# Row sums of attention by small transfers instead of TensorE products, with the stacking transfers cut into six pieces

### What does this kernel compute?

```python
h = take(table, tokens)                       # 8 x 1024 x 192
# attention, 12 heads of 16 channels
q, k, v = (split_heads(layernorm(h) @ W.T) for W in (Wq, Wk, Wv))
scores = q @ k.T * 16 ** -0.5
scores = where(causal, scores, -inf)
out = softmax(scores) @ v                     # the row sum of exp is divided out
h = h + merge_heads(out) @ Wo.T
h = h + ffn(layernorm(h))                     # channel attention, then top 2 of 8 experts
```

### What does the change do?

SyncE's queue takes over the way of the row sums. SUMS is now a transfer from the four sum rows of `on` to a tile of 128 x 16; RECIP inverts it on VectorE; BACK is a transfer to four rows of 512; SPREAD is four transfers that repeat each row over the 16 partitions of its head; NORM multiplies on VectorE from SBUF. The slots are later than before, and the NORM of a first unit half now falls into slot 19 of the second, that of a second half into slot 2 of the next unit's second half. The 12 stacking transfers of a unit, before in one job at slot 9 of the first half, are six jobs of two: at slots 11, 13 and 15 of the first half and 1, 5 and 9 of the second.

```diff
-    BANKED = {"QK": "prep", "V": "prep", "XT": "prep", "SHIFT": "side", "SUMS": "side", "NORM": "side", "OUT": "side"}
+    BANKED = {"QK": "prep", "V": "prep", "XT": "prep", "SHIFT": "side", "OUT": "side"}
...
-                         (9, "STACK", dict(g=prep))]
+                         *((11 + 2 * s, "STACK", dict(g=prep, s=s)) for s in range(3))]
             if g > 0 or outs:
-                side += [(6, "SUMS", dict(g=(g - 1) % G, half=1)), (9, "SPREAD", {}), (12, "NORM", dict(g=(g - 1) % G, half=1))]
+                side += [(6, "SUMS", dict(g=(g - 1) % G, half=1)), (10, "RECIP", {}), (10, "BACK", {}), (14, "SPREAD", {})]
...
-            side += [(6, "SUMS", dict(g=g, half=0)), (9, "SPREAD", {})]
+            side += [(6, "SUMS", dict(g=g, half=0)), (11, "RECIP", {}), (11, "BACK", {}), (15, "SPREAD", {})]
+            if g > 0 or outs:
+                side.append((2, "NORM", dict(g=(g - 1) % G, half=1)))
...
-            side.append((12, "NORM", dict(g=g, half=0)))
+            side.append((19, "NORM", dict(g=g, half=0)))
             if prep is not None:
                 side.append((28 if g == 1 else 4, "VALUES", dict(g=prep)))
+                side += [(1 + 4 * (s - 3), "STACK", dict(g=prep, s=s)) for s in range(3, SLOTS)]
...
-                side += [(17 + 6 * i, "OUT", dict(pair=i, late=False)) for i in range(2)]
+                side += [(22 + 5 * i, "OUT", dict(pair=i, late=False)) for i in range(2)]
...
@@ SyncE @@
-                            wait(sp, stacked, before("STACK", w, STACK_DMAS))
-
-                            sp.wait_ge(part3_done, before("QK", w))
-                            for s in range(SLOTS):
-                                for dst, which, row in ((qs, Q_PARTS[s], 0), (ks, K_PARTS[s], P // 2)):
-                                    sp.dma_start(dst[DH * s:DH * (s + 1), w["g"], :, :],
-                                                 part[which][row:row + P // 2, w["g"] % 2, :]).then_inc(stacked, 16)
+                            s = w["s"]
+                            if s == 0:
+                                wait(sp, stacked, before("STACK", w, STACK_DMAS // SLOTS))
+                                sp.wait_ge(part3_done, before("QK", w))
+                            for dst, which, row in ((qs, Q_PARTS[s], 0), (ks, K_PARTS[s], P // 2)):
+                                sp.dma_start(dst[DH * s:DH * (s + 1), w["g"], :, :],
+                                             part[which][row:row + P // 2, w["g"] % 2, :]).then_inc(stacked, 16)
...
+                        if kind == "SUMS":
+
+                            sp.wait_ge(o_evacuated, before("EVAC", w, 1, 1))
+                            wait(sp, rsum_done, before("RECIP", w))
+                            sp.dma_start(sums[:, :], on[DH:P:32, w["g"], half_of(w)].rearrange("p (j e) -> p j e", j=32)).then_inc(sums_in, 16)
+                        if kind == "BACK":
+
+                            sp.wait_ge(rsum_done, before("RECIP", w))
+                            wait(sp, sums_spread, before("SPREAD", w, 16 * GROUP))
+                            sp.dma_start(rsum_row[:, :].rearrange("p (j e) -> p j e", j=32), rsum[:, :]).then_inc(rsum_back, 16)
+                        if kind == "SPREAD":
+
+                            sp.wait_ge(rsum_back, before("BACK", w, 16))
+                            wait(sp, normed, before("NORM", w))
+                            for h in range(GROUP):
+                                sp.dma_start(rsum_b[32 * h:32 * h + DH, :],
+                                             rsum_row[h:h + 1, :].unsqueeze(1).to_broadcast([1, DH, HALF])).then_inc(sums_spread, 16)
@@ ScalarE @@
-                        if kind == "SPREAD":
-
-                            act.wait_ge(side_drained, before("side", w, 1, 1))
-                            act.activation(rsum_b[:, :, :, :], rsum[:, :].rearrange("p (t h) -> p t h", h=GROUP)
-                                           .unsqueeze(3).to_broadcast([P, 4, GROUP, 32]), ACT.Copy).then_inc(sums_spread, 1)
@@ VectorE @@
-                        if kind == "SUMS":
-                            dve.wait_ge(side_filled, before("side", w, 1, 1))
-                            dve.reciprocal(rsum[:, :], side_ps[:, 0:4 * GROUP]).then_inc(side_drained, 1)
+                        if kind == "RECIP":
+                            dve.wait_ge(sums_in, before("SUMS", w, 16))
+                            wait(dve, rsum_back, before("BACK", w, 16))
+                            apart(dve)
+                            dve.reciprocal(rsum[:, :], sums[:, :]).then_inc(rsum_done, 1)
                         if kind == "NORM":
-                            dve.wait_ge(side_filled, before("side", w, 1, 1))
-                            dve.tensor_tensor(on[:, w["g"], half_of(w)], on[:, w["g"], half_of(w)], side_ps[:, :],
-                                              ALU.mult).then_inc(side_drained, 1)
+                            dve.wait_ge(sums_spread, before("SPREAD", w, 16 * GROUP))
+                            dve.tensor_tensor(on[:, w["g"], half_of(w)], on[:, w["g"], half_of(w)], rsum_b[:, :],
+                                              ALU.mult).then_inc(normed, 1)
@@ TensorE @@
-                        if kind in ("SHIFT", "SUMS", "NORM", "OUT"):
+                        if kind in ("SHIFT", "OUT"):
                             pe.wait_ge(side_drained, before("side", w, 1, 1))
...
-                        if kind == "SUMS":
-
-                            pe.wait_ge(o_evacuated, before("EVAC", w, 1, 1))
-                            for t in range(4):
-                                ins = pe.matmul(side_ps[:, GROUP * t:GROUP * (t + 1)], on[:, w["g"], HALF * w["half"] + P * t:HALF * w["half"] + P * (t + 1)],
-                                                pick[:, :], start=True, stop=True)
-                            ins.then_inc(side_filled, 1)
-                        if kind == "NORM":
-
-                            pe.wait_ge(sums_spread, before("NORM", w, 1, 1))
-                            for t in range(4):
-                                ins = transpose(side_ps[:, P * t:P * (t + 1)],
-                                                rsum_b[:, t, :, :].rearrange("p h c -> p (h c)"), ident[:, :])
-                            ins.then_inc(side_filled, 1)
                         if kind == "OUT":
+                            pe.wait_ge(normed, before("NORM", w))
```

More of the change, by code:

```diff
@@ L166, in tail_order @@
     o.add("SUMS", g=G - 1, half=1)
+    o.add("RECIP")
+    o.add("BACK")
     o.add("SPREAD")
@@ L206, in head_order @@
             o.add("PART", g=g, half=i)
-        o.add("STACK", g=g)
+        for s in range(SLOTS):
+            o.add("STACK", g=g, s=s)
         if g == 0:
@@ L376, in build @@
             identb = sb("identb", [P, P], bf16)
-            pick = sb("pick", [P, GROUP], f32)
-            rsum = sb("rsum", [P, 4 * GROUP], f32)
-            rsum_b = sb("rsum_b", [P, 4, GROUP, 32], f32)
+            sums = sb("sums", [P, HALF // 32], f32)
+            rsum = sb("rsum", [P, HALF // 32], f32)
+            rsum_row = sb("rsum_row", [GROUP, HALF], f32)
+            rsum_b = sb("rsum_b", [P, HALF], f32)
             on = sb("on", [P, G, N], f32)
@@ L408, in build @@
             side_drained = sem("side_drained")
+            sums_in = sem("sums_in")
+            rsum_done = sem("rsum_done")
+            rsum_back = sem("rsum_back")
             sums_spread = sem("sums_spread")
+            normed = sem("normed")
             shifted = sem("shifted")
@@ L487, in _ @@
                 pool.memset(identb[:, :], 0.0).then_inc(const_pool, 1)
-                pool.memset(pick[:, :], 0.0).then_inc(const_pool, 1)
+                pool.memset(rsum_b[:, :], 0.0).then_inc(const_pool, 1)
                 pool.memset(mask[:, :], 0.0).then_inc(const_pool, 1)
@@ L494, in _ @@
                                        pattern=[[-1, P]], channel_multiplier=1).then_inc(const_pool, 1)
-                pool.affine_select(out=pick[:, :], in_=pick[:, :], compare_op=ALU.not_equal, fill=1.0, base=-DH,
-                                   pattern=[[-32, GROUP]], channel_multiplier=1).then_inc(const_pool, 1)
                 pool.affine_select(out=mask[:, HALF - P:HALF], in_=mask[:, HALF - P:HALF], compare_op=ALU.is_ge,
@@ L559, in work @@
                         if kind == "QK":
-                            wait(act, stacked, before("STACK", w, STACK_DMAS, -STACK_DMAS * (w["g"] % 2)))
+                            wait(act, stacked, before("STACK", w, STACK_DMAS // SLOTS, -STACK_DMAS * (w["g"] % 2)))
                             act.wait_ge(prep_filled, before("prep", w, 1, 1))
@@ L605, in _ @@
                 dve.wait_ge(const_dve, 4)
-                dve.wait_ge(const_pool, 9)
+                dve.wait_ge(const_pool, 8)
                 dve.wait_ge(weights_in, 16 * 3)
@@ L612, in work @@
                 def work(order, before, b):
```

(4 more changed lines are left out.)

### Where does the old version spend its time?

How to read it: one execution, slowest core, us unless ns; L and a number is a source line. 1 busy time by engine, 2 the same in 40 slices (tenths; PEclk the granted TensorE clock), 3 DMA queues, 4 the chain that set the end, 5 groups by cost and what they waited for, 6 DMA issues and landing times. The chain is left out here.

```text
span 1938.2 us, 29844 instructions
## 1 busy us (share of the span) xinstructions
PE 1720.1 (89%) x10110; PEld 1084.2 (56%) x10110; DVE 1121.5 (58%) x3271; ACT 895.0 (46%) x1921; POOL 448.0 (23%) x443
## 2 busy tenths in 40 slices
PE   3789999999999999999999968988599999999990
PEld 2234444444444444444443247887489999999990
DVE  4777777777777777777777336666432322333207
ACT  1166566666665665565666514223233433333320
POOL 4354312212212112122221122221012210222105
PEclk9699899999999998998999779999699999999995
DMA  3455322222234222222232000000222211222004
GB/s 61 65 84 80 56 34 34 34 34 34 36 49 49 35 34 34 34 34 34 34 40 28 1 14 1 1 1 1 70 62 62 62 30 31 61 61 62 1 1 130
DMA packets 59257, 77.88 MB, mean 40 GB/s; under 512 B 10386, under 2 KB 35348, under 8 KB 59124
## 3 DMA queue, kind: packets, MB, share of 16 engines
q1 hardware_dynamic: 56052, 69.92, 22.0%
q0 software_dynamic: 3072, 6.30, 1.6%
HBM read 31.75 MB, written 6.29 MB: 20 GB/s over the span
## 5 line engine op out<-in xcount | busy, mean ns | idle before, releaser
L584 ACT ACTIVATE prob<-score_ps 128x512 f32<-128x512 f32 (+3 forms) x1152 | 528.0, 489 | 397.7 <-PE score_ps L742 381.9
L651 DVE CUSTOM_DVE_ANT_0 max_ps<-max_ps,mask 128x128 f32<-128x128 f32 (+3 forms) x768 | 369.6, 501 | 95.4 <-PE max_ps L725 92.9
L742 PE MATMUL score_ps<-qs,ks 98*128 98x512 bf16 (+3 forms) x1152 | 382.9, 341 | 39.2 <-ACT prob L584 25.6
L725 PE MATMUL max_ps<-ks,qs 96*128 96x512 bf16 (+3 forms) x1152 | 382.1, 340 | 25.5 <-DMA ks<-part 10.4
L655 DVE TENSOR_REDUCE maxima<-max_ps 128x1 f32<-128x512 f32 x384 | 264.0, 688 | 109.4 <-PE max_ps L725 108.9
L742 PEld LDWEIGHTS score_ps<-qs,ks 98*128 98x128 bf16 x1152 | 115.6, 101 | 372.3 <-ACT prob L584 284.9
L531 POOL TENSOR_SCALAR_AFFINE_SELECT prob<-prob 128x512 f32<-128x512 f32 x192 | 122.5, 638 | 749.8 <-ACT prob L584 749.7
L1580 PE MATMUL z_ps<-pj,act_h 128*128 128x192 f32 x1536 | 278.3, 326 | 0.6 <-DVE pj L1450 0.6
L1369 ACT ACTIVATE act_h<-fc_ps,fcb 128x512 f32<-128x512 f32 x192 | 132.0, 687 | 312.0 <-PE fc_ps L1567 311.9
L1580 PEld LDWEIGHTS z_ps<-pj,act_h 128*128 128x128 f32 x1536 | 256.3, 189 | 13.6 <-ACT act_h L1369 0.9
L760 PE MATMUL o_ps<-prob,v 128*17 128x512 f32 (+3 forms) x2304 | 252.7, 509 | 5.4 <-POOL prob L531 5.4
(11 more groups left out here) (166 smaller groups left out, 1984.9 us busy)
## 6 DMA issues: line engine op xcount, KB each, us to landing
qs<-part SPq DMA_DIRECT2D x144, 128.0 KB
ks<-part SPq DMA_DIRECT2D x144, 128.0 KB
pj<-in_pj_w SPq DMA_DIRECT2D x16, 576.0 KB, 5.3
fc_raw<-in_fc_w SPq DMA_DIRECT2D x16, 384.0 KB, 3.6
fc_raw<-in_fc_w SPq DMA_DIRECT2D x32, 192.0 KB, 3.9
out_rows<-nrm SPq DMA_DIRECT2D x8, 768.0 KB, 3.9
qs<-shift_row SPq DMA_DIRECT2D x96, 4.0 KB
pjb<-in_pj_b SPq DMA_DIRECT2D x16, 96.0 KB, 5.9
```

What stands on the lines that cost most here:

```text
L584: act.activation(prob[:, w["before"].get("BLOCK", 0) % PROBS, w["h"], c:HALF], score_ps[:, w["before"].get("SCORE", 0) % 2, c:HALF], ACT.E ...
L651: dve.tensor_tensor_reduce(out=max_ps[:, n % MAX_BANKS, 0:keys], in0=max_ps[:, n % MAX_BANKS, 0:keys], in1=mask[:, HALF - keys:HALF], scal ...
L725: pe.matmul(max_ps[:, n % MAX_BANKS, 0:keys], qs[0:STACK, w["g"], w["h"], P * w["t"]:P * (w["t"] + 1)], ks[0:STACK, w["g"], w["h"], HALF * ...
L742: pe.matmul(score_ps[:, w["before"].get("SCORE", 0) % 2, c:HALF], ks[:, w["g"], w["h"], P * w["kt"]:P * (w["kt"] + 1)], qs[:, w["g"], w["h ...
```

### How long did it take before?

| what | value |
| --- | --- |
| median of 3 runs | 1944.31 us |
| the profiled execution | 1939.99 us, span 1938.2 us |
| granted TensorE clock over the span | 0.938 |
| TensorE busy | 1720.1 us (89%) |
| VectorE busy | 1121.5 us (58%) |
| ScalarE busy | 895.0 us (46%) |
| GpSimd busy | 448.0 us (23%) |
| SyncE's DMA queue | 56052 packets, 69.92 MB, 22.0% of 16 engines |

### Did it help?

New time over old: 1.0515, so slower.

The changed kernel takes 2048.78 us (median of 4 runs, 2044.44 to 2051.43) against 1945.10 us before on the same chip: 5.2% slower, ratio 1.0515, 95% interval 1.0444 to 1.0586. The prediction was 1901 us.

A forecast was written before the change was run, and what follows sets the result against it. The prediction took TensorE to bound attention: 1942 us, less 67 us of work taken off it, plus 26 us given back (some 10 in covered waits, 6 at the last unit, 10 for late transfers), gives 1901 us, between 1876 and 1942 us.

The forecast's parts named there:

- TensorE is the limit of attention, and the removed products are worth 1.4 us each, 67 us in all: Attention: TensorE busy 186.6 to 190.3 of 200 us; picking sums and transposing reciprocals leave it, 48 x 1.4 = 67 us gained.
- Some 10 us of waits for ScalarE and VectorE that the products had covered: Attention: TensorE's waits for ScalarE and VectorE, until now covered by the removed products, give back some 10 us.
- About 6 us at the last unit: Last unit: three small transfers follow each other with nothing to cover them, giving back some 6 us.
- 10 us for transfers that come late in the units: Units: VectorE waits in order for RECIP and NORM, 4 slots of about 0.85 us after their transfers; 10 us allowed in all.
- The strongest way to the other side, about 2020 us: Every unit: small transfers behind stacking pieces, VectorE stops, TensorE's clock falls; 5.5 us in 24 units, 130 against 51 gained.

### Why was the prediction wrong?

The main cause: VectorE runs its jobs in one fixed order, and it reached NORM, the multiplication by the spread reciprocals, before these had come by their chain of transfers. It stood there 140 us in all, TensorE ran out of free banks for its maxima products behind it (its wait for maxima rose from 8 to 109 us), and the granted clock fell after each stop, which made the same work of TensorE 40 us longer in attention. Moving jobs alone, NORM and the output projection to later slots and four of the six stacking pieces behind the spread of the first half, took the kernel from 2048.78 to 1916.13 us with the same work and the same transfers. VectorE then waited for no transfer of the sums from 100 to 1060 us; in the last units it still waited 25.7 us at NORM and 11.7 us at RECIP, where the reciprocals are made.

- **TensorE is the limit of attention, and the removed products are worth 1.4 us each, 67 us in all.** This held. With the jobs moved TensorE was busy 1656.1 us in place of 1720.1, 64.0 us less at the same granted clock (0.939 and 0.938). The kernel took 1916.13 us against 1946.71 us of the kernel before on the same chip, only 31 us less, because TensorE's waits in attention were 86.8 us in place of 45.6.
- **Some 10 us of waits for ScalarE and VectorE that the products had covered.** The right kind, too small: without the waits for the sums, TensorE's wait for exponentials was 41.7 us (23.2 before) and that for maxima 23.9 (8.1 before), 34 us more together.
- **About 6 us at the last unit.** Right: from the end of the last copy of an output out of PSUM to NORM's start it was 1128.64 to 1132.84, 4.2 us, and became 1226.43 to 1237.31, 10.9 us; 6.7 us more.
- **10 us for transfers that come late in the units.** This is the step that failed. A unit of work is one group of four heads, done in two halves, and each half sends its sums once along the chain. The forecast put RECIP and NORM 4 slots, some 3.4 us, behind their transfers, and never added up the links of the chain. From the first of the four spreading issues to NORM it takes 6.4 us (first halves) to 7.05 us (second halves) where VectorE waits. The whole way from RECIP to NORM is 0.3 us to the issue of the transfer back to rows, 2.0 us to its landing (3.3 where SyncE issues four stacking pieces in between) and these 6.4 to 7.05 us, 8.6 to 10.6 us together; VectorE came to NORM after 6.4 and 5.6 us. TensorE's extra waits in attention are 166.2 - 45.6 = 121 us, not 10.
- **The strongest way to the other side, about 2020 us: VectorE stops in every unit and TensorE's clock falls.** This is what happened, at a chance of 0.10 and outside the range of 1876 to 1942 us. It put a stop at 1.5 to 2 us of TensorE's time and the clock behind it at 4 us a unit. Measured are about 5 us of TensorE's extra waits a unit (121 us over 24) and about 1.7 us of clock (40 us over 24), so part of the nearness of 2020 to 2048.78 us is luck: one term was too small and the other too large. Its reason was half right. It put the lateness down to stacking pieces ahead in the queue, but with the pieces cut to a sixteenth of their bytes the kernel still took 2041.49 us: the spread is late by itself, and what the pieces cost it is mainly SyncE's time to issue them, 0.6 us each, in order, ahead of it. The sums on their way to RECIP are delayed by more than SyncE's issuing, by the pieces ahead in the queue as far as the trace tells (5.3 us from issue to RECIP with NORM alone put later, 2.03 us with nothing ahead), a wait that was hidden behind the one at NORM.
- **The sum, after the fact, of the profiled executions.** In attention TensorE loses 64 us of products and gains 40 us by a lower granted clock, both read against the kernel with the jobs moved, whose clock is that of the kernel before (0.939 and 0.938 over the span, against 0.910). It is idle 126 us longer there (235.1 us in place of 109.5), and the stages behind attention take 6 us more. Together that is +108 us, the whole difference of the two spans, 2046.3 and 1938.2 us. The forecast had no term for the clock in its sum.

Two faults were hidden one behind the other. With NORM alone put later the kernel still took 2035.82 us, because VectorE then stood 115.7 us at RECIP for sums that SyncE issued late, behind six stacking and two shift transfers, and that landed 5.3 us after their issue; with the spread alone left out it took 1950.51 us, with 72.3 us at RECIP. Moving the stacking pieces of the changed kernel alone was not run.

### What carries over to other kernels?

When work leaves a full engine for a chain of transfers, add up the chain link by link (issue time of every transfer, here 0.6 us; the landing, here 2 us with nothing ahead; what the issuing engine has to issue first and what is ahead in its queue) and place the job that uses its end at least that far behind, for an engine that works in order stops everything behind that job. After moving such a wait, look for the next one before judging: here the later places of NORM and the output projection alone brought 13 us, together with those of the stacking pieces 133. Cutting the large transfers in pieces was free by itself (1948.20 against 1944.23 us, within the spread of the executions) and still decides when a small one behind it goes out.

### What did the runs show of the hardware that I had not expected?

- Reading one partition 16 times is slow. The spread of 128 KB, four transfers that each read a single row, ran at 29 GB/s with the DMA engines at a share of 0.81, where the stacking transfers ran at 118 GB/s. With 16 source rows for each transfer the landing came 1.9 us after the issue in place of 4.5, first issue to NORM was 3.9 us in place of 6.4 for the sums of a first half (6.3 in place of 7.05 for a second one, with stacking pieces beside it), and the kernel was 47 us faster. The Trainium skill, "SBUF — State Buffer", section "Door 1: The DMA port swizzle (why `[64,N]` ≈ `[32,N]`)", says that a transfer's rate follows the number of ports that its partitions reach, 27.6 GB/s measured for partitions 0 to 3, which share one port. The 29 GB/s of this trace, whose four source rows are partitions 0 to 3, agree; no run tells the port from the repeated reading.
- A transfer costs SyncE about 0.6 us to issue whatever its size (8 KB of sums 0.58 us, 128 KB of stack 0.59 us). Now and then an issue takes 2 us or more when several stacking transfers are ahead (2.25 us at 634.35 us in the changed kernel). 29 of its 679 issues up to 1250 us are over 1.2 us, against 4 of 680 with the pieces at a sixteenth of their bytes. Of the 6.4 us of the spread, 2.45 are its four issues.
- In the changed kernel TensorE stopped for 4.55 us, from 634.05 to 638.60 us. Its granted clock was 0.50 from 637.0 to 643.8 us, so that it worked 5.2 us at the lower level after the stop.
